# Keys and queries reloaded in pieces of 32 partitions, and fills moved to the first layer's expert stage

## The diff under test

Keys and queries are kept in DRAM so that the parts of two neighbouring pieces of a stack lie next to each other (the first part of the keys is stored twice), and one transfer fills 32 partitions; three transfers fill a stack instead of six. The second half of the queries is issued after the row of maxima. The blank rows of the slot table and the side tables are written at the start of each expert of the first layer's expert stage, from a block of 8 blank rows and a block of zeros that GpSimd makes ahead of that stage.

```diff
-PARTS = (0, 0, 1, 1, 0, 2), (0, 1, 0, 1, 2, 0)
+Q_SLOTS = (1,), (2,), (0,)
+K_SLOTS = (0, 2), (1,), (3,)
+Q_PAIRS = 1, 1, 0
+K_PAIRS = 0, 1, 2
...
-    K_LOADS = (6 * 16, 7 * 16)
-    K_SPILLS = (3 * 16, 4 * 16)
+    K_LOADS = (3 * 16, 4 * 16)
+    K_SPILLS = (4 * 16, 5 * 16)
     Q_SPILLS = 3 * 16
-    Q_LOADS = 6 * 16
+    Q_LOADS = 3 * 16
...
-        k_scratch = nc.dram_tensor("k_scratch", (B, NCH, 3, DH, H, CH), BF16).ap()
+        k_scratch = nc.dram_tensor("k_scratch", (B, NCH, 4, DH, H, CH), BF16).ap()
...
+        BLANKS = E1 // E0
+        blanks = work[:, 4096:4096 + BLANKS * (XW + 1)].rearrange("p (e n) -> p e n", e=BLANKS)
+        zeros = ot[:, 0:2, :].rearrange("p g t -> p (g t)")
...
                 def load_keys(dst, sem, r, i):
-                    for g, part in enumerate(PARTS[1]):
-                        sp.dma_start(dst[DH * g:DH * (g + 1), :, :],
-                                     k_scratch[r, ds(i, 1), part, :, :, :].rearrange("c d h t -> d (c h) t")
+                    for g, slot in enumerate(K_PAIRS):
+                        sp.dma_start(dst[2 * DH * g:2 * DH * (g + 1), :, :],
+                                     k_scratch[r, ds(i, 1), slot:slot + 2, :, :, :].rearrange("c a d h t -> (c a d) h t")
                                      ).then_inc(sem, 16)
...
                             for part in range(3):
-                                sp.dma_start(k_scratch[r + 2, ds(i, 1), part, :, :, :].rearrange(
-                                    "c d (m h) t -> h d (c m) t", m=KD), k_parts[:, part, :, :]).then_inc(z["k_spilled"], 16)
+                                for slot in K_SLOTS[part]:
+                                    sp.dma_start(k_scratch[r + 2, ds(i, 1), slot, :, :, :].rearrange(
+                                        "c d (m h) t -> h d (c m) t", m=KD), k_parts[:, part, :, :]).then_inc(z["k_spilled"], 16)
...
                             for part in range(3):
-                                sp.dma_start(q_scratch[row_q % B, part].rearrange("d (m h) t -> h d m t", m=KD),
+                                slot = Q_SLOTS[part][0]
+                                sp.dma_start(q_scratch[row_q % B, slot].rearrange("d (m h) t -> h d m t", m=KD),
                                              q_parts[:, part, :, :]).then_inc(z["q_spilled"], 16)
...
             rows(0)
+            pool.wait_ge(at[0]["oT_ps"], NTOK // P)
             pool.wait_ge(at[0]["row_stored"], B * 16)
             pool.wait_ge(s["pads_made"], 1)
+            pool.memset(zeros, 0.0).then_inc(s["blanks_made"], 1)
+            pool.memset(blanks[:, :, 0:XW], 0.0).then_inc(s["blanks_made"], 1)
+            pool.iota(blanks[:, :, XW].bitcast(I32), pattern=[[0, BLANKS]], base=NTOK, channel_multiplier=1
+                      ).then_inc(s["blanks_made"], 1)
...
+                def queries_in(b, half_):
+                    heads = slice(half_ * (H // 2), (half_ + 1) * (H // 2))
+                    for g, slot in enumerate(Q_PAIRS):
+                        act.dma_start(q_stack[b % 2][2 * DH * g:2 * DH * (g + 1), heads, :],
+                                      q_scratch[b % B, slot:slot + 2, :, heads, :].rearrange("a d h t -> (a d) h t")
+                                      ).then_inc(z[f"q_stacked_{half_}"], 16)
...
-                    for half_ in range(2):
-                        heads = slice(half_ * (H // 2), (half_ + 1) * (H // 2))
-                        for g, part in enumerate(PARTS[0]):
-                            act.dma_start(q_stack[row_k % 2][DH * g:DH * (g + 1), heads, :],
-                                          q_scratch[row_k % B, part][:, heads, :]).then_inc(z[f"q_stacked_{half_}"], 16)
+                    queries_in(row_k, 0)
                 if row_a is not None:
...
                     act.dma_start(q_stack[row_a % 2][ROW_MAX:ROW_END, :, :], mT[:, :]).then_inc(z["max_rows"], 16)
+                if row_k is not None:
+                    queries_in(row_k, 1)
...
                     act.dma_start(tokens(row_table[l], row_c), x[:, :, :]).then_inc(z["row_stored"], 16)
-                    if l == 0:
-                        act.dma_start(slot_rows[1].rearrange("(p e) n -> p e n", e=E1
-                                                             )[:, row_c * (E1 // B):(row_c + 1) * (E1 // B), :],
-                                      blank[:, :].unsqueeze(1).to_broadcast((P, E1 // B, XW + 1))
-                                      ).then_inc(s["blank_filled"], 16)
-                        for table in side:
-                            act.dma_start(tokens(table, row_c), blank[:, 0:D].unsqueeze(1).to_broadcast((P, TT, D))
-                                          ).then_inc(s["blank_filled"], 16)
...
+            act.wait_ge(s["blanks_made"], 3)
             for e in range(E0):
                 n, before = steps_of_expert(act, e)
+                act.dma_start(slot_rows[1].rearrange("(p e) n -> p e n", e=E1)[:, e * BLANKS:(e + 1) * BLANKS, :], blanks
+                              ).then_inc(s["blank_filled"], 16)
+                for table in side:
+                    act.dma_start(table[e * T:(e + 1) * T, :].rearrange("(p t) n -> p (t n)", p=P), zeros
+                                  ).then_inc(s["blank_filled"], 16)
```

More of the change, by code:

```diff
@@ L252, in build @@
             wcol0_staged wcol0_ready idx0_ready out0_ready experts0_added
-            blank_filled xgT_ps xgT_kept egu_ps esilu_ready eact_ready
+            blank_filled blanks_made xgT_ps xgT_kept egu_ps esilu_ready eact_ready
             ey_ps ey_ready""")
```

## The program it belongs to

```python
x = x + xattn0(layernorm(x), ctx, ctx, mask_SxS2)        # 16 heads of 16
x = x + experts0(layernorm(x))                           # 8 experts, top 2
x = x + xattn1(layernorm(x), ctx, ctx, mask_Bx1x1xS2)    # 16 heads of 16, biases
x = x + experts1(layernorm(x))                           # 64 experts, top 8, 128 rows each, and a shared one

def xattn(query, key, value, mask):
    scores = q @ k.T / sqrt(16)          # per head, masked
    return softmax(scores) @ v @ wo
```

## Baseline

| quantity | value |
|---|---|
| time, median of 3 runs | 2108.61 us (2106.35 to 2120.49) |
| profiled execution: its time, its span | 2109.53 us, 2107.7 us |
| PE busy | 1397.8 us (66%) |
| VectorE, ScalarE, GpSimd busy | 886.0, 656.2, 697.0 us |
| mean granted clock of the matmul engine | 0.847 |
| DMA | 243.51 MB in 165562 packets, mean 116 GB/s |
| queries into their stack | x192, 128.0 KB each, 10.8 us from issue to landing |
| keys, maximum pass | x96, 128.0 KB each, 7.0 us |
| keys, exponent pass | x96, 128.0 KB each, 14.9 us |
| blank rows of the slot table | x8, 1284.0 KB each, 27.9 us |
| blank rows of the side tables | x16, 512.0 KB each, 14.1 us |
| expert rows of the first layer, 256 at a time | x37, 265.0 KB each, 3.1 us |

### One profiled run, no edit

One profiled execution on the slowest core, in us unless ns is written; L12 is line 12 of the kernel. 1 busy time (PEld: TensorE's weight loads), 2 busy tenths in 40 slices (PEclk: granted clock), 3 DMA queues, 4 the chain that ended last, 5 costly groups with the idle time before them and its releaser, 6 DMA issues. The chain is left out here.

```text
span 2107.7 us, 29908 instructions
## 1 busy us (share of the span) xinstructions
PE 1397.8 (66%) x7998; PEld 894.4 (42%) x7998; DVE 886.0 (42%) x2547; ACT 656.2 (31%) x1214; POOL 697.0 (33%) x636
## 2 busy tenths in 40 slices
PE   0457577495964872899952467797797778556870
PEld 0244344253542532777731234444344434325660
DVE  6154363452634532233321555475574564222330
ACT  0113233141421340322211144364463445302220
POOL 0010102020220123544521111073463544575672
PEclk9768797787977996999976688998898999877995
DMA  2363636638287246555535643655726713206988
GB/s 85 76 117 66 111 65 158 109 96 166 71 181 150 80 122 192 108 84 89 84 78 127 123 80 70 124 149 138 162 69 114 156 33 100 88 11 198 303 128 161
DMA packets 165562, 243.51 MB, mean 116 GB/s; under 512 B 26653, under 2 KB 138955, under 8 KB 159274
## 3 DMA queue, kind: packets, MB, share of 16 engines
q1 hardware_dynamic: 95066, 140.82, 26.7%
q10 hardware_dynamic: 32176, 53.26, 13.5%
q0 software_dynamic: 38176, 47.72, 12.0%
HBM read 146.02 MB, written 134.76 MB: 133 GB/s over the span
## 5 line engine op out<-in xcount | busy, mean ns | idle before, releaser
L1425 DVE TENSOR_REDUCE mxu<-sc 128x2 f32<-128x512 f32 x512 | 330.6, 687 | 448.4 <-PE sc L749 274.5
L1147 ACT ACTIVATE work<-yy 128x512 f32<-128x512 f32 x512 | 279.7, 596 | 570.9 <-PE yy L761 358.3
L745 PE MATMUL sc<-k_max,q_stack 96*128 96x256 bf16 (+1 forms) x1024 | 231.3, 296 | 333.3 <-DMA k_exp<-k_scratch 139.3
L647 POOL DMA_INDIRECT slot_rows<-xw_row,slots x320 | 313.4, 979 | 115.6 <-issue 95.1
L745 PEld LDWEIGHTS sc<-k_max,q_stack 96*128 96x128 bf16 (+1 forms) x1024 | 98.1, 104 | 432.7 <-issue 305.8
L758 PE MATMUL yy<-q_stack,k_exp 102*128 102x512 bf16 x512 | 190.2, 410 | 23.3 <-DMA q_stack<-mT 17.5
L611 POOL TENSOR_TENSOR rstd_front<-var_front,half 128x4 f32<-128x4 f32 x16 | 16.4, 1027 | 425.6 <-DVE var_front L1344 425.6
L659 POOL MEMSET ot<- 128x2048 f32 x16 | 28.9, 1805 | 369.9 <-PE sc L991 369.9
L674 POOL DMA_INDIRECT row_table<-work,idx x72 | 111.1, 1543 | 109.6 <-DVE work L1662 99.2
L749 PE MATMUL sc<-ident_b,mask 128*128 128x128 bf16 x1024 | 138.6, 234 | 0.0
L772 PE MATMUL mm<-work,v_now 128*32 128x512 f32 x1024 | 133.1, 603 | 3.8 <-ACT work L1147 2.4
(11 more groups left out here) (241 smaller groups left out, 2227.7 us busy)
## 6 DMA issues: line engine op xcount, KB each, us to landing
q_stack<-q_scratch ACTq DMA_DIRECT2D x192, 128.0 KB, 10.8
q_scratch<-fore SPq DMA_DIRECT2D x48, 256.0 KB
k_max<-k_scratch SPq DMA_DIRECT2D x96, 128.0 KB, 7.0
k_exp<-k_scratch SPq DMA_DIRECT2D x96, 128.0 KB, 14.9
fore<-in_w SPq DMA_DIRECT2D x32, 384.0 KB, 5.3
slot_rows<-blank ACTq DMA_DIRECT2D x8, 1284.0 KB, 27.9
work<-slot_rows SPq DMA_DIRECT2D x64, 160.5 KB, 3.8
work<-slot_rows SPq DMA_DIRECT2D x37, 265.0 KB, 3.1
```

Source lines behind the costliest of these rows:

```text
L647: pool.indirect_dma_start(out=slot_rows[l], out_offset=bass.IndirectOffsetOnAxis(ap=slots[b % 2][:, t, k:k + 1].bitcast(U32), axis=0), in_ ...
L745: last = pe.matmul(sc_a[v % 2][:, t, :], q_a[0:rows, h, columns], k_max[0:rows, h, :], start=True, stop=bool(l))
L1147: act.activation(probs[:, h % RING, c, :], sc_b[c], ACT.Exp).then_inc(z["exp_done"], 1)
L1425: dve.tensor_reduce(mxu[:, 2 * (v % 2):2 * (v % 2) + 2, v // 2], sc_a[v % 2], AX.X, ALU.max).then_inc(z["a_read"], 1)
```

## A guess before measuring

It took the 16 partitions of each key and query piece as the limit on loads the matmul engine waits for. Gains of 190 us less 30 us of costs save 160 us, giving 1949 us, 8 in 10 between 1885 and 2040 us.

## Timing with the edit

Run time went down by 6.5%.

The changed kernel took 1976.69 us (median of 4 runs, 1973.27 to 1988.41) against 2112.7 us of the kernel before (4 runs, 2106.35 to 2120.49): a ratio of 0.9353, 95% interval 0.9300 to 0.9407. The profiled execution of the changed kernel took 1988.41 us, its span is 1986.6 us. It was the longest of the four, and the spans of the two traces differ by 121.1 us where the medians differ by 136.0.

The account below looks back on a forecast made before the run.

Parts of the forecast that it names:

- The step that the whole forecast rests on: Attention phase heads: 16 partitions per piece limit key and query loads at 131 GB/s; 32 would give an estimated doubling.
- 10.5 us less waiting for the exponent keys in each of 14 places: Attention phase heads: of the 16.5 us mean wait for exponent-pass keys, 10.5 us go, 14 times, 147 us.
- The rate part: Phase-head loads of keys and queries: at an estimated 200 GB/s, 3.1 MB take 15.5 us, 8.5 us less.
- The part for the queries: Attention phase heads: the second half of the queries coming behind the keys is worth some 2 us more.
- 9 us less in each layer's first wait: Start of each layer's attention: the wait for the maximum pass's keys shrinks, 2 x 9 = 18 us.
- 15 us from the clock: Matmul engine: shorter standstills keep the granted clock up (0.50 right behind one), saving some 15 us.
- 10 us from taking the fills out of the attention: Attention phases: moving 18.9 MB of fills out of them saves 10 us more.
- 28 us lost in the expert stage: Expert stage receiving the fills: bursts and memsets charged at 8 x 3 + 4 = 28 us.
- late gathers: Expert stage: fill bursts of 2.4 MB hold up its single-buffered gathers, charged 8 x 3 us.
- The memsets ahead of the padding rows: Expert stage: memsets stand ahead of its padding rows, charged 4 us.
- 2 us for the extra key copy: Key storage: the extra key copy costs 2 us.
- The strongest case against: Loads gain nothing, DMA engines being full; eight bursts each stop the expert stage 8 us: 2155 us; slower by over 1%: 0.05.

## Afterwards

### Why the prediction was right, and where its sum was off

It said that the kernel would take 1949 us, between 1885 and 2040; it took 1977. The main cause of the gain is the number of partitions that one load of keys or queries spans. With the loads cut back to 16 partitions and all else of the change kept, the kernel took 2131.4 us; with the same number of loads of the same size, cut so that each spans 32 partitions, it took 1969.6 us. These 162 us are more than the whole gain of 136 us.

- The step that the whole forecast rests on, that the 16 partitions of each piece limit the loads that the matmul engine waits for: shown. The same 128 KB of exponent keys landed in 13.8 us on 16 partitions and in 6.2 us on 32, in two kernels whose transfers are as many and as large. In the window from 6 to 12 us behind the fifth phase's first key load the core moved 131 GB/s in the kernel before and in the one with pieces of 16, and 248 GB/s in both kernels with pieces of 32, with the DMA engines shown as busy each time (1.04 to 1.06). Such a window counts all traffic, so the ratio is not that of the loads alone. The page "SBUF — State Buffer" of the Trainium skill, section "Door 1: The DMA port swizzle", says that partitions 0 to 15 reach 4 ports of the buffer and 0 to 31 reach 8, with 104 and 189 GB/s measured for 1 MiB; the runs agree in direction and about in size, and show nothing of ports themselves.
- 10.5 us less waiting for the exponent keys in each of 14 places, 147 us, of which 8.5 us each (119 us) from a rate of 200 GB/s and 2 us each (28 us) from issuing the second half of the queries later: these waits fell by 147.3 us, from 230.9 to 83.6. The rate part held: against the kernel with pieces of 16 (206.6 us) they are 123.0 us shorter in the changed kernel, and 112.7 us shorter with as many pieces of 32. The part for the queries was sized too large: with both query halves issued first, the waits were 93.2 us, 9.6 us more, and the time was not clearly longer. That the total matched is partly chance, since it also contains 4.4 us from the missing fills (88.0 us with the fills put back), which the prediction counted apart, and about 10 us that no run isolates.
- 9 us less in each layer's first wait, 18 us: 9.2 us in all. This term was sized twice too large. In the first layer the engine already stood idle before the first keys were asked for: in a wait of 22.8 us the load was issued at 104.4 us and the matmul came at 118.3 us. Only the part behind the issue could shrink, and it went from 13.9 to 8.8 us.
- 15 us from the clock: open. In the changed kernel's trace the matmul engine was busy in the two attentions for 507.3 + 565.8 us, before for 511.1 + 565.4, only 3 us less, and even that lacks 52 matmul records. But that was the kernel's slowest execution, at a mean granted clock of 0.868; in its others it was 0.873 to 0.878. In the two kernels that differ only in the pieces' partitions the same work took 19.6 us less with 32 (1056.1 against 1075.7 us), at 0.88 and 0.87 against 0.83. So the clock can give what was expected, and how much it gave the changed kernel in the median is not known.
- 10 us from taking the fills out of the attention: 12.2 us in the changed kernel's trace, measured by putting them back, and 23 to 30 us against two other traces with the fills moved. 28 us lost in the expert stage: that stage was 224.2 us before, 250.9 after, and 226.1 with the fills put back, so 24.8 us are the fills'. The prediction named late gathers, and that step was mostly wrong: the waits for gathered blocks grew by 3.0 us, those for the work of VectorE that stands behind late scatter-adds by 15.2 us, and the matmul engine's own busy time in the stage by 7.8 us, at a granted clock of 0.93 against 0.98. The memsets ahead of the padding rows took another 3.3 us, which stand in the first attention. So the move of the fills is worth nothing: 1975.8 us without it, 1976.7 with it.
- 2 us for the extra key copy: not isolated. With pieces of 16 and the rest of the change, the second attention was 11.0 us longer than before, which this copy or the later query half may explain.
- Left out of the sum: waits that took the place of those that went. The wait for the context chunk grew by 10.8 us, and the second expert stage was 4.8 us longer in the profiled execution; no run isolates either. Between the two traces the saving was 121.1 us, 39 short of the 160 forecast; these two, the first waits (9 us) and the clock (12 us) make up 36 of them. Between the medians it was 136 us, 24 short, and which of the terms is smaller there the traces can't say.
- The strongest case against, that full DMA engines and not partitions set the rate, with 2155 us: false, as the two kernels with equal transfers show. Its terms don't add up to its figure either: eight stops of 8 us on 2109 give 2173. It would have been close to right (2131.4 us) for a kernel that moves the fills and keeps pieces of 16 partitions.

### What to carry to other kernels

Where a stack is filled in pieces from DRAM, lay the parts out in DRAM so that one transfer spans 32 partitions and not 16, even at the price of storing one part twice (wider pieces were not measured); cutting the transfers smaller along the free axis, from 256 to 128 KB, cost nothing that these runs can measure. A DMA share of 1.0 in the profile doesn't say that the bytes are at their limit: read the GB/s beside it. Moving bulk writes into a stage that looks compute-bound wasn't free here, where that stage has a scatter and a gather in its loop: it cost 24.8 us there and brought no gain in the whole.

### What had not been expected of the hardware

The DMA engines are shown busy at 1.04 while moving 131 GB/s and at 1.04 while moving 248: packets to pieces of 16 partitions take longer for the same bytes, 4091 us of packet time in ScalarE's queue against 2863 us, though the latter has more packets (21936 against 18864). The kernel whose key loads bring 4 KB to each partition was not slower (1969.6 us, interval of its ratio 0.9280 to 0.9348) than the one with 8 KB (1976.7 us, 0.9300 to 0.9407).
